# Causal attention of one layer regrouped into units of four heads and one query tile, with two loads and one weight split moved

## What was changed

Attention goes by units of one group of heads and one query tile. A block (X) becomes a pair of key blocks: 2 x 128 keys x up to 128 queries x 4 heads, of which tile 0 has two per group and tile 1 four. First come tile 0's units of groups 0 to 3, then tile 1's of the same groups, then both tiles' of groups 4 to 7 in turn. Each unit has its own shift (8 rows of the transposed maxima and not 16), its own accumulation in `po` (128 columns and not 256), its own copy out of it into one of two halves of `po_s`, transpose and division. The first block follows 20 events. In the stair matmul all four heads go in one instruction, and both blocks of a pair start at the first query of the earlier one. The lag of the sums behind the blocks is two blocks of the new kind and not three of the old.

The biases are loaded in front of the feed-forward weight, and the second tile of x between its chunks; the first routing and the first tile's rank columns go between the weight's chunks. Of the second layer's query weight, the low halves are taken among the scores of tile 2 and not behind them, and ScalarE copies its last two chunks before it writes the high half.

```diff
+UNITS = [(u, i) for i in range(2) for u in range(NSTK)] + [(u, i) for u in range(NSTK, GROUPS) for i in range(2)]
+def pieces(i):
+    return [(h, kh) for kh in range(i + 1) for h in range(HG)]
+def block_pairs(i):
+    return 2 * (i + 1)
+def pair_from(i, p):
+    return first_query(2 * p) if p // 2 == i else 0
...
+def score_queue():
+    first = [("S", u, 0, n) for u in range(NSTK) for n in range(HG)]
+    first += [("S", u, 1, n) for u in range(2) for n in range(HG)]
+    first += [("S", u, 1, n) for u in range(2) for n in range(HG, 2 * HG)]
+    queue = first + [("S", u, i, n) for u, i in UNITS[NSTK + 2:] for n in range(len(pieces(i)))]
+    for u, i in UNITS:
+        at = queue.index(("S", u, i, len(pieces(i)) - 1)) + 1
+        queue.insert(min(at + (2 if UNIT_AT[u, i] > 1 else 4), len(queue)), ("SHIFT", u, i))
+    return queue
...
+        if e[1] >= NSTK:
+            return last_of[e[1] - NSTK, 1] + 3
+        return LATE_AT if e[0] == "S" and e[2] == 1 and e[3] >= HG else 0
...
-LAG = 3
-PROJECT_AT = ((GROUPS - 2) * T + 5, (GROUPS - 2) * T + 9)
-EARLY, START = NSTK * HG + 2 * HG, 10
+LAG = 2
+LATE_AT = 6
+PROJECT_AT = (42, 44)
+EARLY, START = 14, 6
...
-            sp.dma_start(xs[:, 1, :], x_t[1]).then_inc(x_in[1], 16)
+            sp.dma_start(biases[:, NQ:], biases_d.partition_broadcast(P)).then_inc(S["bias_in"], 16)
             for c in range(CH):
+                if c == 2:
+                    sp.dma_start(xs[:, 1, :], x_t[1]).then_inc(x_in[1], 16)
                 sp.dma_start(raws[1][:, c, :], wff_d[c * P:(c + 1) * P]).then_inc(wff_in[c], 16)
-            sp.dma_start(biases[:, NQ:], biases_d.partition_broadcast(P)).then_inc(S["bias_in"], 16)
...
             for n in range(len(JOBS)):
+                if n == len(JOBS) - 1:
+                    shift_rows(*UNITS[0])
                 write_parts(n)
...
+            shift_rows(*UNITS[1])
             written(*range(len(JOBS) - 3, len(JOBS)))
             for u in range(SECOND_EARLY):
                 load_keys(u, HALF, SEQ, second_in[u])
+                shift_rows(*UNITS[2 + u])
...
                 for b in range(2):
-                    for j in range(2):
-                        last = te.matmul(view[:, b, j * 256 + q0:(j + 1) * 256], k_stk[slot][0:KR + 2, 2 * b + j, kb * P:(kb + 1) * P],
-                                         q_stk[slot][0:KR + 2, 2 * b + j, q0:QS], start=(j == 0), stop=(j == 1 and not stairs),
-                                         skip_group_check=True)
+                    kb = 2 * p + b
+                    stairs = kb // (T // 2) == i and kb not in OWN
+                    for j in range(HG):
+                        last = te.matmul(view[:, b, j * P + q0:(j + 1) * P], k_stk[slot][0:KR + 2, j, kb * P:(kb + 1) * P],
+                                         q_stk[slot][0:KR + 2, j, i * P + q0:(i + 1) * P], start=(j == 0),
+                                         stop=(j == HG - 1 and not stairs), skip_group_check=True)
                     if stairs:
...
+                        last = te.matmul(view[:, b].rearrange("p (j q) -> p j q", j=HG)[:, :, q0:q1], stair[:, k0:k0 + P],
+                                         identb[:, q0:q1].unsqueeze(1).broadcast_to([P, HG, q1 - q0]),
...
+                for b in range(2):
+                    for j in range(HG):
+                        last = te.matmul(po[j * OW:(j + 1) * OW, q0:P], vpad[:, 2 * p + b, u * HG + j, :],
+                                         probs[:, n % P_RING, b, j, q0:P], start=(p == 0 and b == 0),
+                                         stop=(p == 2 * i + 1 and b == 1), tile_position=(0, j * OW))
...
                 if t == 2:
+                    high_of_wq(2)
                     high_of(raws[0], wq_p, "wq_r", "wq_in", 16)
-                    high_of_wq(2)
...
                 elif t == 2:
                     scores0(t, 0)
+                    low_of(t, 0)
+                    low_of(t, 1)
                     stats(t + 2, 1)
                     sums(b)
+                    low_of(t, 2)
                     scores0(t, 1)
                     maxima0(t)
                     less_maxima0(t)
-                    low_of(t, 0)
-                    low_of(t, 1)
+                    low_of(t, 3)
...
-            stats(1, 1)
             dve.wait_ge(S["bias_in"], 16)
             v.tensor_reduce(bias0[:, 0:NQ], raw_bq.rearrange("p (f r) -> p f r", r=REP), AX.X, ALU.add).then_inc(S["wq_sum"], 1)
             dve.wait_ge(S["wq_sum"], CH + 1)
-            routing(0)
             for c in range(CH):
+                if c == 1:
+                    routing(0)
+                    stats(1, 1)
                 dve.wait_ge(S["wff_r"], c + 1)
```

More of the change, by code:

```diff
@@ L109, in parts_written @@
     return 16 * 2 * (1 + sum(buffer_of(n) == buffer_of(job) for n in range(job)))
-def attention_plan():
[L115 to L123, removed]
+def score_queue():
[7 more added lines that the diff above has]
+    return queue
@@ L124, in attention_plan, with earliest @@
+def attention_plan():
+    queue = score_queue()
+    blocks = [(u, i, p) for u, i in UNITS for p in range(block_pairs(i))]
+    last_of = {(u, i): n for n, (u, i, p) in enumerate(blocks)}
+    def earliest(e):
+        if e[1] >= NSTK:
+            return last_of[e[1] - NSTK, 1] + 3
+        return LATE_AT if e[0] == "S" and e[2] == 1 and e[3] >= HG else 0
+    plan, queue = queue[:EARLY + START], queue[EARLY + START:]
     project = [("PROJ", i, n) for i in range(NQT) for n in range(1 + 3 * DONE_C)]
-    for x in range(GROUPS * T):
-        u, kb = divmod(x, T)
-        plan.append(("X", u, kb))
+    given, rate, out = 0, len(queue) / (PROJECT_AT[0] - 1), []
+    for x, e in enumerate(blocks):
+        assert ("SHIFT", *e[:2]) in plan, e
+        plan.append(("X", *e))
@@ L128, in attention_plan @@
         if x > PROJECT_AT[-1]:
-            more = min(len(project), -(-len(project) // (GROUPS * T - x)))
+            more = min(len(project), -(-len(project) // (len(blocks) - x)))
             plan, project = plan + project[:more], project[more:]
[L131 to L136, removed]
+        if out:
+            plan.append(out.pop())
@@ L137, in attention_plan @@
+        if x >= LAG:
+            done = blocks[x - LAG]
+            plan.append(("PV", *done))
+            if last_of[done[:2]] == x - LAG:
+                out.append(("OUT", *done[:2]))
+        while given < min(len(queue), rate * (x + 1)) and x >= earliest(queue[given]):
             plan.append(queue[given])
@@ L144, in attention_plan @@
                 plan.append(("LESS", i))
-    return plan + [("PV", GROUPS - 1, kb) for kb in range(T - LAG + 1, T)] + [("OUT", GROUPS - 1)]
-LAG = 3
-PROJECT_AT = ((GROUPS - 2) * T + 5, (GROUPS - 2) * T + 9)
+    for done in blocks[-LAG:]:
+        plan.append(("PV", *done))
+    return plan + out + [("OUT", *UNITS[-1])]
+LAG = 2
+LATE_AT = 6
+PROJECT_AT = (42, 44)
 DONE_C = CH - 1
-EARLY, START = NSTK * HG + 2 * HG, 10
+EARLY, START = 14, 6
 PLAN = attention_plan()
@@ L158, with last_block @@
 TAIL = S_AT[("TURN", 0)]
+def last_block(u, i):
+    return X_AT[("X", u, i, block_pairs(i) - 1)] + 1
 def s_bank(k):
@@ L226, in build @@
         pmx = sb("pmx", [P, NSTK, HG, 3])
-        nshift = sb("nshift", [P, 2, HG, NQT], BF16)
-        shift_t = [sb(f"shift_t{n}", [2 * HG * NQT, P], BF16) for n in range(NSTK)]
-        rsum = sb("rsum", [P, NQT, HG])
+        nshift = sb("nshift", [P, 2, HG], BF16)
+        shift_t = [sb(f"shift_t{n}", [2 * HG, P], BF16) for n in range(NSTK)]
+        rsum = sb("rsum", [P, HG])
         with ExitStack() as later:
             masked = later.enter_context(nc.sbuf_tensor("masked", [P, 2, HALF], BF16))
-            po_s = later.enter_context(nc.sbuf_tensor("po_s", [P, QS], F32))
+            po_s = later.enter_context(nc.sbuf_tensor("po_s", [P, 2, P], F32))
             on = later.enter_context(nc.sbuf_tensor("on", [P, NQT, HEADS, HD], F32))
@@ L242, in build @@
         prod_av = sb("prod_av", [P, HD, HKV, HD])
-        with nc.sbuf_tensor("probs", [P, P_RING, HG, QS], F32) as probs:
+        with nc.sbuf_tensor("probs", [P, P_RING, 2, HG, P], F32) as probs:
             pass
@@ L413, in _ @@
             for e in PLAN:
-                if e[0] == "SHIFT":
-                    shift_rows(e[1])
+                if e[0] == "SHIFT" and UNIT_AT[e[1:]] >= NSTK:
+                    shift_rows(*e[1:])
                     u = SECOND_EARLY + e[1]
@@ L706, in s_free, with score_piece, shifts @@
                 return ps[:, s_bank(S_AT[e]), :]
-            def score_piece(u, n):
-                h, qt, kh = PIECES[n]
-                if n == 0:
+            def score_piece(u, i, n):
+                h, kh = pieces(i)[n]
+                if i == 0 and n == 0:
                     pe.wait_ge(first_in[u % NSTK], (u // NSTK + 1) * 16 * 2 * NPARTS)
-                elif u < NSTK and n == HG:
+                elif u < NSTK and i == 1 and n == 0:
                     pe.wait_ge(tile1_in[u], 16 * NPARTS)
```

(103 more changed lines are left out.)

94 lines of the change are left out of this document (41 added, 53 removed).

## The program it belongs to

```python
xn = _layernorm(x)
x = x + _L0_attn_ref(xn, Wq, bq, Wk, bk, Wv, bv) + _L0_ffn_ref(xn, W, b, A, B, gate_w, gate_b)
xn = _layernorm(x)
x = x + _L1_attn_ref(xn, wq, wk, wv, wo) + _L1_ffn_ref(xn, A1, B1, Wr)

def _L1_attn_ref(x, wq, wk, wv, wo):      # T = 1024, n_head = 32, h = 16
    ...
    q, k, v = (proj(wq), proj(wk), proj(wv))
    q = _apply_rope(q, sin, cos)
    k = _apply_rope(k, sin, cos)
    scores = jnp.einsum('bnth,bnsh->bnts', q, k) * (1.0 / math.sqrt(h))
    scores = jnp.where(causal, scores, -jnp.inf)
    attn = jax.nn.softmax(scores, axis=-1)
    out = jnp.einsum('bnts,bnsh->bnth', attn, v)
    return jnp.einsum('btc,dc->btd', out.transpose(0, 2, 1, 3).reshape(B, T, C), wo)
```

## The kernel as it stood

| | before |
|---|---|
| time, median of 3 | 277.67 us (277.62 to 278.58) |
| profiled execution, its own time | 278.26 us |
| its span (slowest of 8 cores) | 276.5 us (cores 266.8 to 276.5) |
| busy: TensorE, VectorE, ScalarE, GpSimd | 231.4, 200.3, 128.7, 113.6 us |
| score matmuls of blocks (L746) | 256, busy 32.8 us |
| stair matmuls (L752) | 96, busy 18.3 us |
| weighted sums (L766) | 512 records, busy 25.0 us |
| score pieces (L718) | 96, busy 38.4 us |
| exponentials (L1063) | 64, busy 43.7 us |

### Profiler output for the unedited kernel

How to read it: one execution, slowest core, us unless ns; L and a number is a source line. 1 busy time by engine, 2 the same in 40 slices (tenths; PEclk the granted TensorE clock), 3 DMA queues, 4 the chain that set the end, 5 groups by cost and what they waited for, 6 DMA issues and landing times.

```text
span 276.5 us, 4756 instructions; the slowest of 8 cores (266.8 to 276.5 us)
## 1 busy us (share of the span) xinstructions
PE 231.4 (84%) x1629; PEld 155.5 (56%) x1629; DVE 200.3 (72%) x492; ACT 128.7 (47%) x239; POOL 113.6 (41%) x102
## 2 busy tenths in 40 slices
PE   0628888679999999999886996489789799999984
PEld 0326655468777877788564751035445456666552
DVE  2647888997699898969899289676747688883201
ACT  3476475621646454541524531025647357675421
POOL 4426594954757689988313500000107201011100
PEclk9986999959999999999999899558979799999995
DMA  6997056500022202022267045625907526000002
GB/s 152 292 265 222 0 168 143 150 0 1 2 57 58 57 2 57 0 60 71 53 114 161 0 97 130 117 59 136 217 4 145 101 62 130 0 3 3 0 2 76
DMA packets 32357, 23.29 MB, mean 84 GB/s; under 512 B 23245, under 2 KB 26829, under 8 KB 31950
## 3 DMA queue, kind: packets, MB, share of 16 engines
q1 hardware_dynamic: 32334, 23.00, 35.0%
HBM read 18.50 MB, written 4.46 MB: 83 GB/s over the span
## 4 chain that ended last, share of the span: by engine, by line
PE 61%; DVE 14%; DMA 11%; SPq 5%; issue 4%; ACT 3%; POOL 1%; DVEq 0%; ACTq 0%; POOLq 0%
PE ps L556 25%; PE ps L766 7%; PE ps L718 6%; PE ps L746 6%; DMA k_stk<-kparts 6%; PE ps L562 4%; DMA biases<-in_biases 3%; PE ps L568 2%; PE ps L663 2%; PE ps L806 2%; DVE ps L1141 2%; SPq L369 1%; DVE ps L1159 1%; PE ps L693 1%; PE ps L752 1%
## 5 line engine op out<-in xcount | busy, mean ns | idle before, releaser
L1063 ACT ACTIVATE probs<-ps 128x1024 f32<-128x1024 f32 (+3 forms) x64 | 43.7, 709 | 52.6 <-PE ps L746 33.9
L1376 DVE CUSTOM_DVE_ANT_0 masked<-ps,stair 128x512 bf16<-128x512 f32 x64 | 41.6, 687 | 16.7 <-PE ps L718 16.5
L534 POOL TENSOR_SCALAR_AFFINE_SELECT probs<-probs 128x512 f32<-128x512 f32 x16 | 10.2, 635 | 91.3 <-ACT probs L1063 91.3
L718 PE MATMUL ps<-k_stk,q_stk 96*128 96x512 bf16 x96 | 38.4, 432 | 9.0 <-DMA k_stk<-kparts 6.4
L480 POOL TENSOR_TENSOR prod_qk<-qkv 128x1024 f32<-128x1024 f32 x16 | 37.9, 2382 | 9.4 <-DVE qkv L1112 5.9
L491 POOL TENSOR_TENSOR prod_av<-pe,qkv 128x1024 f32<-128x1024 f32 x15 | 35.6, 2388 | 9.5 <-ACT pe L955 9.5
L746 PE MATMUL ps<-q_stk,k_stk 98*128 98x256 bf16 (+5 forms) x256 | 32.8, 245 | 0.8 <-DMA q_stk<-shift_t 0.8
L746 PEld LDWEIGHTS ps<-q_stk,k_stk 98*128 98x128 bf16 x256 | 21.2, 103 | 12.0 <-issue 3.1
L766 PE MATMUL ps<-probs,vpad 128*32 128x256 f32 (+5 forms) x512 | 25.0, 316 | 0.0
L930 ACT CAST part<-ps 128x512 bf16<-128x512 f32 x30 | 17.5, 584 | 15.7 <-PE ps L562 8.6
L451 POOL TENSOR_TENSOR rstd<-vare,neg_half 128x1 f32<-128x1 f32 x16 | 8.8, 549 | 35.6 <-DVE vare L1105 32.6
(11 more groups left out here) (169 smaller groups left out, 511.3 us busy)
## 6 DMA issues: line engine op xcount, KB each, us to landing
kparts<-part SPq DMA_DIRECT2D x16, 192.0 KB, 3.3
xs<-in_x SPq DMA_DIRECT2D x8, 256.0 KB, 6.5
k_stk<-kparts SPq DMA_DIRECT2D x8, 192.0 KB, 3.9
k_stk<-kparts SPq DMA_DIRECT2D x12, 128.0 KB, 4.3
k_stk<-kparts SPq DMA_DIRECT2D x4, 384.0 KB, 5.4
raws<-in_wq SPq DMA_DIRECT2D x4, 256.0 KB, 5.4
raws<-in_wff SPq DMA_DIRECT2D x4, 256.0 KB, 8.0
raws<-in_wk SPq DMA_DIRECT2D x1, 1024.0 KB, 9.8
```

The lines of the kernel that those rows point to most:

```text
L718: te.matmul(bank, q_stk[u % NSTK][0:KR, h, qt * P:(qt + 1) * P], k_stk[u % NSTK][0:KR, h, kh * HALF:(kh + 1) * HALF], start=True, stop=Tru ...
L1063: sc.activation(probs[:, n % P_RING, :, q0:QS], src, ACT.Exp, scale=SM_SCALE).then_inc(S["x_read"], 1)
L1376: v.tensor_tensor_reduce(masked[:, k % 2, :], src, stair[:, :], 1.0, -3.0e38, ALU.add, ALU.max, col).then_inc(S["s_read"], 1)
```

## Forecast, written ahead of the run

Attention was taken as bound first by VectorE's row maxima, later by TensorE. Of 11 us from the earlier first block some 4 remain; 277.7 - 4 - 2 - 1 = 270.7 us, predicted as 270.5, between 264 and 277.

## Measured

Slower: a run takes 3.0% more time than it did.

The kernel after takes 286.68 us (median of 4, 284.57 to 290.69) against 278.12 us for the kernel before, run beside it: a ratio of 1.030, 95% interval 1.023 to 1.036. It is slower by some 8 us. Some executions run longer with a lower clock on one die; ratios and their intervals leave these out, medians and ranges do not. The profiled execution took 284.57 us, the shortest of the four; its span is 282.8 us (cores 273.2 to 282.8).

A forecast was written before the change was run, and what follows sets the result against it.

The forecast's parts named there:

- The first block would come earlier: Start of attention: first block behind 20 events instead of 34, fourteen events at 0.7 to 0.8 us, some 11 us earlier.
- The start would give 3 us: Kernel start: 2 us from the biases' transfer leaving the chain, perhaps 1 us from the query weight's low halves.
- TensorE's work would grow by 8 us: Attention blocks: narrower score matmuls, more weighted-sum records and eight more shift transposes, less stair matmuls; some 8 us more work.
- 5 for scores, 9 for sums, 1 to 2 for transposes, less 6 for stairs: Attention on TensorE: scores 38 us against 32.8, sums 34 against 25.0, shift transposes 1 to 2, stairs perhaps 6 back.
- A full clock and fewer waits would return 6 us: Attention: a full TensorE clock from the start and fewer waits for keys give back some 6 us.
- pieces worth some 5 us: Attention: pieces that used to run before the first block now fall behind it, costing some 5 us there.

## Afterwards

### Why the prediction was wrong

The forecast was 270.5 us, faster by 7; measured was 286.68 against 278.12 us.

**The first block would come earlier: right, and more than said.** The step said 11 us, since 20 events of the plan stand ahead of it and not 34. The first exponential came 15.5 us earlier (166.5 against 182.0 us, medians of the cores), and putting the 34 events back in the new kernel cost 11 to 12 us (298.45 us). The reason given, that row maxima at 0.69 us each hold the first block up, does not stand: in the old kernel, maxima over half of the keys moved neither the first block nor the time (0.998). The chain of waits of the kernel before shows what does (start us, us, what):

```profile
165.99 0.59 ACT part L930
...
167.22 3.34 DMA kparts<-part
...
171.89 3.64 DMA k_stk<-kparts
175.58 0.62 PE ps L718
...
178.14 0.60 DVE masked L1376
...
180.76 2.33 DMA q_stk<-shift_t
```

The last tile's keys go out to device memory and come back before the last maxima can be formed. A block of tile 0 needs only the first half of the keys, so the change takes this trip off its path. With the 34 events put back in the new kernel, the same load of keys (172.02 us, 3.43 us long, core 1) stands ahead of the first block again. The step had named this dependence only in passing, so its 11 us came near for another reason than the one it was worked out from.

**The start would give 3 us: not shown.** With the start's part of the change alone, the old kernel took 277.71 against 278.54 us, with no interval. The biases' wait on the chain was replaced by those for the loads of the weights.

**TensorE's work would grow by 8 us: near in size, wrong in reason.** The step's own terms (5 for scores, 9 for sums, 1 to 2 for transposes, less 6 for stairs) add up to 9 to 10 and not 8; it priced the narrower instructions by the busy time of their lines. With every block matmul of the old kernel cut in two the time did not change (0.9998). From one matmul's start to the next, without idle time, core traces from 220 to 245 us give for a group before 32 x 72 ns for scores, 12 x 71 for stairs, 64 x 42 for sums, 2 x 0.16 us for output transposes and 0.17 us for the shift, 6.3 us; after 48 x 53, 6 x 151, 96 x 32.5 ns, 2 x 0.21 and 2 x 0.17 us, 7.3 us. That is 1.0 us for a group, 8 for the kernel, as an estimate: from 84 added columns for each head, more batches of sums, and a shift and an output for each unit. How it divides among these is not shown. The stairs gave nothing back, though their line's busy time fell from 18.3 us to 13.2 (8.0 + 5.2 by form). The Trainium skill (Perfetto Trace Analysis, Identifying the Most-Contended Engine) says that the busy share of matmuls is not a good measure of how close a kernel is to roofline, because pipelined instructions look smaller in the trace. The traces agree that busy time misleads: the score matmuls' line fell from 32.8 to 30.7 us of busy time while its start-to-start time rose from 2.3 to 2.5 us for a group.

**A full clock and fewer waits would return 6 us: this step failed.** It is where the forecast turned round. Both cost time instead. TensorE's time over the blocks can be divided into its work at full clock (its busy time, less what the granted clock took from it), the part taken by the clock (busy time multiplied by one minus the granted clock) and its idle time. Means of the eight cores of each profiled execution, in us:

| | before | after | after, first block behind 34 events | after, half maxima |
|---|---|---|---|---|
| first exponential to the first of group 4 | 42.4 | 55.7 | 59.5 | 56.9 |
| work at full clock | 34.1 | 39.1 | 36.8 | 39.1 |
| taken by the clock | 4.2 | 8.7 | 12.3 | 6.7 |
| idle | 4.2 | 7.9 | 10.4 | 11.2 |
| from there to the end of the last | 38.3 | 46.5 | 43.3 | 44.3 |
| work at full clock | 37.6 | 43.0 | 41.7 | 42.7 |
| taken by the clock | 0.0 | 0.6 | 0.0 | 0.0 |
| idle | 0.7 | 2.8 | 1.7 | 1.6 |

The work ahead of group 4 is the same within 0.7 us in all cores of before and of after, whatever their clock. The first stretch in core 1, before and after (TensorE busy, then weight loads, VectorE, ScalarE, GpSimd; granted clock; transfers):

```profile
180.25:223.04 42.79, 38.39 (x467) 23.29 (x467) 29.88 (x85) 24.41 (x39) 10.00 (x12) 0.90 0.51 109
```

```profile
165.21:218.05 52.84, 47.22 (x633) 28.42 (x636) 36.91 (x115) 25.49 (x36) 5.08 (x8) 0.85 0.48 111
```

- The work, with the pieces that moved, grew by 10.4 us (5.0 and 5.4); the forecast had put down 8 and 5. This part is right in size. The step's "pieces worth some 5 us" are 16 (33 ahead of the first block before, 17 after, counted in the plan), at 0.23 us of TensorE and 0.7 to 0.8 us of VectorE each. When group 4 begins, 64 are done and not 73, so 9 are left over for the second half.
- The clock took 5.2 us more (4.5 and 0.6) where the forecast had it give some back. The plan holds tile 1's second half of pieces back until block 6, and then puts seven pieces and a shift between two blocks. TensorE takes the plan in its order, with three banks for the pieces, and goes at VectorE's pace there; then its clock falls. In core 1 of the kernel after (timeline of TensorE, then windows):

```profile
177.56 0.39 PE L761 MATMUL ps<-k_stk,q_stk 96*128 96x512 bf16 x1 [0.36 <-DVE pmx L1423]
178.26 0.91 PE L761 MATMUL ps<-k_stk,q_stk 96*128 96x512 bf16 x2 [0.31 <-DVE pmx L1423]
180.00 0.22 PE L767 MATMUL ps<-identb,nshift 128*8 128x128 bf16 x1 [0.82 <-DVE nshift L1438]
180.65 0.39 PE L761 MATMUL ps<-k_stk,q_stk 96*128 96x512 bf16 x1 [0.44 <-DVE pmx L1423]
```

```profile
175.00:183.00 8.00, 5.92 (x62) 2.70 (x62) 5.57 (x21) 2.53 (x5) 0.64 (x1) 0.90 0.07 15
183.00:191.00 8.00, 7.66 (x69) 4.59 (x72) 4.89 (x14) 2.39 (x4) 0.00 (x0) 0.50 0.34 79
```

  After waits of 0.3 to 0.8 us each, the next 8 us run at 1.2 GHz, with TensorE busy 7.66 of them. That these waits bring the clock down is argued from the order in time; no run took them away.
- TensorE's idle time grew by 5.9 us (3.7 and 2.1) where the forecast had fewer waits for keys. For group 4's reload TensorE waits 1.7 to 7.1 us in the cores after, and 1.8 to 3.7 before. Moving the output weight's load behind the reload gave waits of 2.1 to 5.2 us for the shift rows behind the same transfers, and letting group 4's pieces in later 0.9 to 5.7 us; the kernel took 288.75 and 287.45 us, no gain from either.

**The main cause.** The blocks take 21.5 us longer from the first exponential to the last, and that outweighs the 15.5 us of the earlier start. Of the 21.5 us, 10.4 are more work on TensorE, 5.2 its lower clock and 5.9 its waits. The forecast had the work at 13 and the other two at minus 6; they came to plus 11, a swing of 17 us, about as much as the forecast missed by.

Putting the 34 events back bears this out: it leaves fewer pieces between the blocks ahead of group 4, and TensorE's work there falls by 2.3 us, but the plan bunches them more (12 between two blocks), and the stretch takes 3.8 us longer, all of it clock and idle time. Maxima over half of the keys do not shorten that stretch (56.9 against 55.7 us): the clock takes 2.0 us less, and TensorE idles 3.3 us more, with a wait for group 4's keys of 4.2 to 7.9 us in every core. In the second half, those shorter maxima returned 1.6 us of the 7.6, and five pieces fewer (with the 34 events put back) 2.6, as medians of the cores. The division says where the time went, not what relief would return: leaving out the stairs, 7 us of TensorE's work, showed no gain clear of the noise (a ratio to the old kernel of 1.026 against 1.030).

What stays open: why 7 us less of TensorE's work return so little; how much of the clock's and the waits' part comes from the bunch of pieces and how much from the reload, since each attempt on one moved the wait to another. A plan that lets the pieces in evenly, without the bunch, would tell; it was not run. Nor was a run with both engines relieved at once.

### What to carry to other kernels

Work that an earlier start skips is not saved: price it on every engine that it needs, in the stretch in which it comes due, and look whether that stretch has room. Look in the plan itself for places where work that was held back comes due in one lot, and for the transfer that the next stretch waits for; here the clock's part and the waits ahead of group 4 doubled, from some 8 to some 17 us. A gain from the clock or from waits belongs in a sum only with a row that says where the loss sits and why the change removes it: before, the two together were some 8 us in this stretch, and the forecast counted 6 of them back without such a row.

### What the runs showed of the hardware

Cutting bf16 score matmuls of up to 256 columns and f32 sums in two was all but free: 72 ns from start to start became 50 ns, with three matmuls where there had been two, and 42 ns for a record of the sums became 28, again three for two. A stair matmul over four heads gained nothing on two over two heads: 151 ns against 2 x 71. TensorE's idle time did not always cost clock: with the added columns dropped and the sums done two pairs at a time it idled 4.25 of 31.99 us in core 1 with the granted clock at 1.00. The transfers' queue was the surprise: three orders of the same loads left TensorE waiting near 205 us, up to 7.1, 5.2 and 5.7 us in the worst core, once for keys and twice for the two small rows of the shift, which are issued behind them.
